# Separate step positions for the first and the last of eight batches

### What is the reference?

```python
h = jnp.maximum(_layernorm(x, axis=-1), 0.0)
x = x + _L0_gnn_ref(h, adj, ...)   # adj @ h, then an MLP 128 -> 512 -> 128 with RMS norm and SiLU
h = jnp.maximum(_layernorm(x, axis=-1), 0.0)
x = x + _L1_gnn_ref(h, adj, ...)   # three hops of adj_norm @ curr
h = jnp.maximum(_layernorm(x, axis=-1), 0.0)
x = x + _L2_gnn_ref(h, adj, ...)   # 17-tap conv, exp(-dist) * mask @ msg, GRU
h = jnp.maximum(_layernorm(x, axis=-1), 0.0)
x = x + _L3_gnn_ref(h, adj, ...)   # attention over adj, softmax, @ word
```

### What does the change do?

The table of places (`WHEN`) and the table of shifts (`LATER`) get new numbers. Two tables come on top: `FIRST` shifts steps of batch 0 and `FINAL` steps of batch 7, for each engine by itself. The list of each engine is now sorted over all eight batches at once. The instructions, their operands, buffers and semaphores stay as they are.

```diff
 ROUND = 400
 WHEN = [
-    114, 58, 71, 93, 93, 95, 159, 185, 309, 117, 158, 175, 180, 180, 217, 311, 379, 97, 100, 114, 122, 160, 184,
...
+    379, 359, 377, 381, 387, 382, 24, 350, 351, 387, 387, 376, 382, 410, 426, 421, 427, 434, 407, 435, 400, 401,
...
 LATER = dict(
-    tensor={53: 57, 58: 59, 64: 51, 70: 50, 76: 39, 82: 20, 86: 15, 89: 14, 94: 11, 108: 29, 111: 27, 120: 27,
...
+    tensor={53: 53, 58: 58, 64: 52, 70: 46, 76: 29, 82: 27, 86: 17, 89: 18, 94: 82, 108: 35, 111: 37, 120: 26,
...
+FIRST = dict(
+    tensor={26: -242, 28: -242, 30: -247, 32: -249, 34: -247, 35: -243, 37: -245, 39: -250, 40: -280, 43: -282,
...
+FINAL = dict(
+    tensor={26: -12, 28: -12, 30: 14, 32: 23, 34: 23, 35: 23, 37: 22, 39: 20, 40: -9, 43: -11, 44: -12, 47: -3,
...
 assert len(WHEN) == len(CHAIN)
-BODY, LAST = {}, 0
-for engine, shift in LATER.items():
-    when = [WHEN[n] + shift.get(n, 0) for n in range(len(CHAIN))]
-    BODY[engine] = [(when[n] // ROUND,) + CHAIN[n] for n in sorted(range(len(CHAIN)), key=lambda n: (when[n] % ROUND, -when[n], n))]
-    LAST = max(LAST, max(when) // ROUND)
+
+
+def program(engine):
+
+    own = {0: FIRST[engine], B - 1: FINAL[engine]}
+
+    def when(b, n):
+        return b * ROUND + WHEN[n] + LATER[engine].get(n, 0) + own.get(b, {}).get(n, 0)
+
+    return [(b,) + CHAIN[n] for b, n in sorted(itertools.product(range(B), range(len(CHAIN))), key=lambda s: (when(*s), s))]
...
         def walk(eng, engine, steps):
-            for i in range(B + LAST):
-                for lag, name, *args in BODY[engine]:
-                    if name in steps and 0 <= i - lag < B:
-                        steps[name](i - lag, *args)
+            for b, name, *args in program(engine):
+                if name in steps:
+                    steps[name](b, *args)
```

More of the change, by code:

```diff
@@ L1 @@
+import itertools
 from contextlib import ExitStack
@@ L128 @@
 WHEN = [
[17 rows of a table removed]
-LATER = dict(
-    tensor={53: 57, 58: 59, 64: 51, 70: 50, 76: 39, 82: 20, 86: 15, 89: 14, 94: 11, 108: 29, 111: 27, 120: 27,
[4 rows of a table removed]
[L153 to L161, removed]
@@ L162 @@
-assert len(WHEN) == len(CHAIN)
-BODY, LAST = {}, 0
-for engine, shift in LATER.items():
-    when = [WHEN[n] + shift.get(n, 0) for n in range(len(CHAIN))]
-    BODY[engine] = [(when[n] // ROUND,) + CHAIN[n] for n in sorted(range(len(CHAIN)), key=lambda n: (when[n] % ROUND, -when[n], n))]
-    LAST = max(LAST, max(when) // ROUND)
[17 rows of a table added]
+LATER = dict(
+    tensor={53: 53, 58: 58, 64: 52, 70: 46, 76: 29, 82: 27, 86: 17, 89: 18, 94: 82, 108: 35, 111: 37, 120: 26,
[4 rows of a table added]
+    vector={17: 19, 18: 12, 19: 9, 22: 7, 23: 11, 41: 22, 42: 51, 46: 47, 50: 45, 55: 56, 61: 52, 67: 36, 73:
+        32, 80: 26, 85: 27, 93: 15, 95: 37, 96: 36, 99: 11, 100: 7, 145: 58, 146: 61, 249: 129, 250: 137, 254:
+        49, 256: 58},
+    scalar={21: 6, 24: 3, 25: 15, 27: 5, 29: 9, 31: 13, 33: 17, 36: 16, 38: 16, 45: 98, 48: 88, 52: 109, 57:
[4 rows of a table added]
+    gpsimd={94: 165},
+    sync={321: 25, 348: 289})
@@ new lines @@
+FIRST = dict(
+    tensor={26: -242, 28: -242, 30: -247, 32: -249, 34: -247, 35: -243, 37: -245, 39: -250, 40: -280, 43: -282,
[13 rows of a table added]
+    vector={17: -78, 18: -81, 19: -131, 20: -140, 21: -165, 22: -174, 23: -156, 24: -195, 25: -191, 27: -203,
[12 rows of a table added]
+    scalar={21: -171, 22: -174, 23: -107, 24: -185, 25: -122, 27: -124, 29: -112, 31: -117, 33: -127, 36: -126,
[12 rows of a table added]
+    gpsimd={9: -14, 10: -33, 11: -9, 12: 15, 13: 9, 14: 9, 15: 65, 16: 66, 17: -59, 18: -69, 19: -120, 45: -100,
+        48: -97, 52: -97, 57: -97, 63: -96, 69: -143, 75: -175, 81: -201, 94: 52, 95: -241, 96: -204, 145: -61,
+        146: -20, 175: 5, 178: -2, 180: -21, 249: -24, 250: 8, 266: 15, 273: 9, 283: 1, 305: -21, 316: -24, 327:
+        -24, 336: -32},
+    sync={0: 1, 1: 3, 2: 10, 3: 30, 4: 95, 5: 136, 6: 137, 7: 187, 8: 177, 181: -6, 182: -55, 183: -55, 189:
+        -61, 194: -51, 199: -29, 204: -25, 209: -33, 214: -30, 219: -49, 224: -49, 272: -120, 282: -122, 293:
+        -123, 304: -125, 315: -125, 321: -31, 348: -141})
@@ new lines @@
+FINAL = dict(
+    tensor={26: -12, 28: -12, 30: 14, 32: 23, 34: 23, 35: 23, 37: 22, 39: 20, 40: -9, 43: -11, 44: -12, 47: -3,
[12 rows of a table added]
+    vector={17: 5, 18: 60, 19: 14, 20: 20, 21: 39, 22: 22, 23: -80, 24: -3, 25: -3, 27: -5, 29: -5, 31: -4, 33:
[11 rows of a table added]
+    scalar={21: 25, 22: 40, 23: -135, 24: 5, 27: 13, 29: 9, 31: 5, 33: -7, 36: -7, 41: -1, 42: 2, 45: 3, 46: 1,
[11 rows of a table added]
+    gpsimd={9: 10, 10: 21, 11: 20, 12: 25, 13: 9, 14: 19, 15: 26, 16: 25, 17: 9, 18: 5, 19: -47, 45: -6, 48: 31,
+        52: 31, 57: 31, 63: 31, 69: -17, 75: -28, 81: -10, 94: 442, 95: -22, 96: -11, 145: 132, 146: 143, 175:
+        219, 178: 229, 180: 307, 249: 1090, 250: 1088, 266: 1460, 273: 1414, 283: 1753, 294: 2210, 305: 2470,
+        316: 3071, 327: 3617, 336: 4393},
+    sync={0: 1, 1: 218, 2: 261, 3: 279, 4: 308, 5: 308, 6: 306, 7: 211, 8: 181, 181: 306, 182: 667, 183: 703,
+        189: 1022, 194: 1102, 199: 1139, 204: 1199, 209: 1163, 214: 1190, 219: 1161, 224: 1361, 272: 1952, 282:
+        2205, 293: 2211, 304: 2209, 315: 2209, 321: 3000, 348: 4511})
```

### Where does the old version spend its time?

One profiled execution on the slowest core, in us unless ns is written; L12 is line 12 of the kernel. 1 busy time (PEld: TensorE's weight loads), 2 busy tenths in 40 slices (PEclk: granted clock), 3 DMA queues, 4 the chain that ended last, 5 costly groups with the idle time before them and its releaser, 6 DMA issues.

```text
span 1487.9 us, 19327 instructions
## 1 busy us (share of the span) xinstructions
PE 1316.3 (88%) x6850; PEld 1047.8 (70%) x6850; DVE 1035.3 (70%) x2322; ACT 806.4 (54%) x1312; POOL 261.9 (18%) x353
## 2 busy tenths in 40 slices
PE   4677988999889997999989997999989998899746
PEld 3565667876678676886778776886778766787535
DVE  4454688776887668776787768776777767875365
ACT  3422547555565547555475556655485554754246
POOL 1200203011220203112130202102030121301011
PEclk9988999999999999999999999999999999999958
DMA  9402613247033443137132561335332380321111
GB/s 310 70 0 85 183 44 71 69 134 209 15 87 135 140 106 61 54 135 211 26 83 65 184 149 29 86 135 157 78 72 60 121 231 15 85 65 58 63 30 56
DMA packets 54737, 147.49 MB, mean 99 GB/s; under 512 B 4720, under 2 KB 21232, under 8 KB 54512
## 3 DMA queue, kind: packets, MB, share of 16 engines
q1 hardware_dynamic: 45424, 112.68, 23.3%
q0 software_dynamic: 9216, 33.56, 12.6%
HBM read 142.03 MB, written 4.19 MB: 98 GB/s over the span
## 4 chain that ended last, share of the span: by engine, by line
PE 74%; DVE 11%; ACT 6%; POOL 3%; issue 3%; DMA 3%; SPq 0%; DVEq 0%; ACTq 0%
PE acc_p L1009 7%; PE acc_p L1011 7%; PE acc_p L1010 7%; PE acc_q L1179 7%; PE acc_q L1265 6%; PE tr_q L1009 6%; PE tr_q L1010 5%; PE tr_q L1011 5%; PE tr_q L1018 4%; PE acc_p L1089 2%; PE tr_q L1172 2%; DVE ub L827 2%; DMA adj_in<-in_adj_t 2%; PE tr_p L1018 2%; PE acc_p L1018 1%
## 5 line engine op out<-in xcount | busy, mean ns | idle before, releaser
L1009 PE MATMUL acc_p<-adj_hi,y_lo 128*128 128x512 f32 x512 | 208.8, 408 | 22.2 <-DVE adj_lo L800 21.7
L1011 PE MATMUL acc_p<-adj_hi,y_hi 128*128 128x512 f32 x512 | 203.3, 397 | 0.0
L1010 PE MATMUL acc_p<-adj_lo,y_hi 128*128 128x512 f32 x512 | 202.9, 396 | 0.0
L905 DVE TENSOR_TENSOR a_f<-a_f,row_in 128x512 f32<-128x512 f32 x128 | 89.0, 695 | 99.7 <-ACT a_f L637 98.9
L637 ACT ACTIVATE a_f<-tr_q 128x512 f32<-128x512 f32 x128 | 76.2, 595 | 147.9 <-PE tr_q L1172 147.9
L454 POOL TENSOR_TENSOR rstd<-ve,halves 128x4 f32<-128x4 f32 x64 | 73.5, 1149 | 406.3 <-DVE ve L778 406.2
L1265 PE MATMUL acc_q<-h,pt 128*128 128x128 f32 x1024 | 137.1, 282 | 3.2 <-ACT pt L693 2.2
L1265 PEld LDWEIGHTS acc_q<-h,pt 128*128 128x128 f32 x1024 | 128.6, 197 | 5.0 <-ACT pt L693 2.4
L1179 PE MATMUL acc_q<-a_f,msg 128*128 128x512 f32 x256 | 129.3, 591 | 0.0
L1009 PEld LDWEIGHTS acc_p<-adj_hi,y_lo 128*128 128x128 f32 x512 | 98.2, 192 | 43.2 <-issue 20.8
L693 ACT ACTIVATE pt<-tr_q 128x512 f32<-128x512 f32 x128 | 75.9, 593 | 84.7 <-PE tr_q L1018 84.7
(11 more groups left out here) (243 smaller groups left out, 3024.0 us busy)
## 6 DMA issues: line engine op xcount, KB each, us to landing
adj_in<-in_adj_t SPq DMA_DIRECT2D x64, 512.0 KB, 6.4
conv<-in_adj_t POOLq DMA_DIRECT2D x64, 512.0 KB, 5.8
row_in<-in_adj_t SPq DMA_DIRECT2D x64, 512.0 KB, 3.9
row_in<-in_adj SPq DMA_DIRECT2D x64, 512.0 KB, 3.7
xb<-in_x SPq DMA_DIRECT2D x8, 512.0 KB, 9.3
out<-xb SPq DMA_DIRECT2D x16, 256.0 KB, 4.1
stage_w<-in_wpack SPq DMA_DIRECT2D x1, 1856.0 KB, 16.3
stage_c<-in_cpack SPq DMA_DIRECT2D x1, 704.0 KB, 7.1
```

Source lines behind the costliest of these rows:

```text
L905: dve.tensor_tensor(a, a, row_in[:, slot, fs(s % 2)], ALU.mult).then_inc(a_m_ok.sem, 1)
L1009: pe.matmul(dst, l_lo, r_hi, start=first, stop=False)
L1010: pe.matmul(dst, l_hi, r_lo, start=False, stop=False)
L1011: return pe.matmul(dst, l_hi, r_hi, start=False, stop=last)
```

### How long did it take before?

| | |
|---|---|
| time, median of three runs | 1488.22 us |
| the profiled execution: time, span | 1489.68 us, 1487.9 us |
| TensorE (PE) busy | 1316.3 us, 88% of the span |
| VectorE (DVE) busy | 1035.3 us, 70% |
| ScalarE (ACT) busy | 806.4 us, 54% |
| mean granted TensorE clock | 0.967 |
| chain that ended last, by engine | PE 74%, DVE 11%, ACT 6%, POOL 3%, issue 3%, DMA 3% |
| PE busy in the four stretches of 160 us from 480 to 1120 us | 151.68, 149.25, 149.24, 150.38 us |

### Faster or slower?

Run time stayed within half a per cent, down by 0.27%.

The kernel after takes 1485.86 us, median of twelve runs, against 1489.42 us for the kernel before in the same rounds: a ratio of 0.9973, 95% interval 0.9965 to 0.998. That is 3.6 us faster by the medians. The profiled executions span 1487.9 us before and 1485.2 us after.

What follows compares the result with a forecast made beforehand. TensorE was taken to bound the kernel, busy 1316.3 of 1487.9 us. Gains of 3 us (head), 5 us (tail) and about 7 us (middle) sum to 15 us: 1488 - 15 = 1473 us, range 1449 to 1493 us.

Steps and rivals of the forecast that it cites:

- 3 us at the head: Batch 0 alone at the start: true dependencies hold TensorE and steps 94 to 112 nearly keep their order; 3 us back.
- 7 us in the middle: Six shared batches: a new order with larger shifts may remove a tenth of 65 us TensorE idle, about 7 us.
- 5 us at the tail: Last batch's eight attention blocks, 48 us with a 3.70 us row load on the chain: some 5 us back.
- The other side: Six rounds: `p_` or `q_` step too early, 2 us more each at ub or prow, 1492 us; chance of slower 0.23.

### Why was the prediction right in its direction and wrong in its size?

The forecast was 15 us faster, by three terms: 3 us at the head, 7 us in the middle, 5 us at the tail. Measured are 3.6 us. The main cause: **an 8.2 us gain at the head, nearly all given back by a slower middle.** The ruler is TensorE's eps step, a few small matmuls that come once in each batch. By batch 1's eps step the new order is 8.2 us ahead; over the next six rounds it loses 7.2 us; behind batch 7's eps step it wins 1.7 us (profiles of 1487.9 and 1485.2 us). That the direction was right is partly luck: the middle went the other way than forecast, and a head of 3 us, as forecast, would not have covered it.

- **The head was under-sized.** The prediction took the first loads for true dependencies and gave them 3 us. They were an order, and the old table shows it: the x load has place 114, behind five adjacency loads at 58 to 95. So x was issued behind five loads of 512 KB on one queue and landed at 12.0 us; issued first, it lands at 5.0 us, and the first matmul moves from 20.8 to 13.9 us. It takes two engines to collect that. With only the load queue changed (x and the constants behind it first), the kernel got slower (1494.6 us, ratio 1.0028): GpSimd held rstd, the first norm's scale, until 17.4 us behind a load whose adjacency block now came later, and then the MLP's mean square behind four chained loads until 45.8 us. With the new places of batch 0's first two layers on all engines, and the old tables for the rest, the kernel took 1482.6 us, ratio 0.9952: this is the larger part of the head's gain, and rounds that keep their length carry it to the end.
- **The middle had the wrong sign.** The prediction let a new order of the six shared batches remove a tenth of their idle time, 7 us, since the waits were short and many. That was no argument: nothing in the rows said which waits would go and which would come. It was also misread for prow, an attention result of VectorE: 9.0 of its 16.0 us were one wait in the last batch, so the middle had seven waits of 1 us to give. The mean round grew from 171.8 to 173.0 us. VectorE now does two groups of statistics for the next batch's first norm before it finishes ker_l, one factor of the third layer's distance product, and TensorE waits 1.06 us for it in each round. The first group fills time that VectorE spent waiting before; the second makes ker_l late. With the statistics alone moved back behind ker_l, the rounds are 171.8 us again and the kernel takes 1480.1 us, ratio 0.9923.
- **The other side was named, at another place.** The prediction's strongest way to a slower kernel was a step placed too early on an in-order engine, 2 us in each of six rounds at the waits for ub (a result of VectorE in the first layer's MLP) or prow. The mechanism is the one that came, at 1.2 us a round. But the wait is ker_l; ub went from 16.8 to 17.5 us in the whole run, and prow fell from 16.0 to 12.0 us. It was priced as a tail of the forecast and belonged into its sum.
- **The tail was right in kind.** Of 5 us foreseen for the last batch's attention, 2.0 us came (54.6 to 52.6 us), and the row load of 3.7 us left the chain. Other profiles with the new order of the last batch show up to 7 us here; how much of that is the order and how much TensorE's granted clock, a mean of 0.74 to 0.85 between its two levels (1.2 and 2.4 GHz) in these stretches, was not separated.

The Trainium skill ("PSUM — Partial Sum Buffer", section "Engine vs sequencer instructions") says that the queues of ScalarE, VectorE and GpSimdE are strict first-in, first-out. The two losses traced here agree: with the load queue alone changed, rstd could have run by 8.1 us and ran at 17.4 us, and in the kernel after ker_l comes 1.4 us late behind statistics that nobody awaits yet.

### What carries over to other kernels?

When a change only reorders in-order engines, its price is read where a step of the next stage jumps ahead of one that the bottleneck engine awaits: list what moved ahead of each awaited step before summing gains, and set apart what only fills time in which the engine waited anyway. A gain at the head has to be followed through every engine to the first instruction of the bottleneck, since one engine left in the old order can hold all of it, as GpSimd did here. And a shared round multiplies what it costs: 1.2 us in each of six rounds took back 7.2 of the 8.2 us that the head had won; measure head, round and tail apart, with one step per batch as the ruler.

### What did the runs show of the hardware?

The 512 KB load of x took 4.25 us as the first on its queue and 8.81 us behind five loads of the same size (profiles after and before); with x put back behind them in the new order it took 9.50 us. An accumulating load on GpSimd's queue blocks more than its tile where, as in this kernel, each issue waits until the load before has landed: with the load queue alone changed, four of them in a row held GpSimd from 26.7 to 45.2 us, and the small addition behind them could not run before. Statistics whose input had not landed held VectorE some 2 us a round, and the round grew by 2.9 us (171.8 to 174.7 us); in the new order, with the input there, the same two groups cost 1.2 us.
